# Weights of two feed-forward layers split ahead of use, once a stage

### Which function is being tuned?

```python
# ffn0, after dequantising Wg, Wu [2048, 256] and Wd [256, 2048]
gate, up = xt @ Wg.T, xt @ Wu.T
out = (gelu_tanh(gate) * up) @ Wd.T
# ffn1: combine [T, 32] holds the weights of the chosen experts
g = einsum('th,ehm->etm', xf, gate_w)
u = einsum('th,ehm->etm', xf, up_w)
eo = einsum('etm,emh->eth', silu(g) * u, down_w)
routed = einsum('te,eth->th', combine, eo)
shared = silu(xf @ sh_gate_w) * (xf @ sh_up_w) @ sh_down_w
# the whole
x = x + 0.5 * ffn0(ln(x)); x = x + attn0(ln(x)); x = x + 0.5 * ffn0(ln(x))
x = x + 0.5 * ffn1(ln(x)); x = x + attn1(ln(x)); x = x + 0.5 * ffn1(ln(x))
```

### What does the change do?

`feed_forward` loads and splits its 16 weight tiles during the first chunk and keeps both parts on chip for all four chunks. TensorE's order runs on across the chunk boundaries. In the other three chunks it also carries one step of an expert's weights a turn: SyncE loads 256 KB of raw weights, ScalarE makes the high part, VectorE the low part, and SyncE stores 512 KB to memory. The two feed-forward stages together do 96 such steps. `experts` then loads high and low parts already split, in five blocks of 256 KB beside the routing weights, straight into the tiles that the matmuls read; each block has one buffer, freed by the matmuls. ScalarE makes the high part of the 48-row tail one turn later. Table loads of ScalarE are written by hand: one at the start of each block, two in each chunk of the second attention.

```diff
-def feed_forward(nc, k, tag, rows, w_gu, w_dn, func):
+def feed_forward(nc, k, tag, w_gu, w_dn, func, expert_raw, expert_split):
...
+        gu_high, gu_low = one("gu_high", [P, T0, 2 * HID], F32R), one("gu_low", [P, T0, 2 * HID], F32R)
+        dn_high, dn_low = one("dn_high", [P, T0, HID], F32R), one("dn_low", [P, T0, HID], F32R)
+        ex_raw, ex_split = two("ex_raw", [P, 2, PIECE]), two("ex_split", [P, 2, 2, PIECE], F32R)
...
+                def expert_load(s):
+                    b, before = s % 2, per_run // 2 * run + s // 2
+                    if before:
+                        sp.wait_ge(ex_low_done[b], before)
+                    sp.dma_start(ex_raw[b][:], expert_raw[per_run * run + s]).then_inc(ex_in[b], 16)
+
+                def expert_store(s):
+                    b, before = s % 2, per_run // 2 * run + s // 2
+                    sp.wait_ge(ex_low_done[b], before + 1)
+                    sp.dma_start(expert_split[per_run * run + s], ex_split[b][:].bitcast(F32)).then_inc(ex_stored[b], 16)
...
+                def chunk(c, more=True):
+                    for t in range(2, T0):
+                        gate_up(c, t)
+                        down(c, t - 2)
+                    for t in range(2):
+                        if more:
+                            gate_up(c + 1, t)
+                        down(c, T0 - 2 + t)
...
             @block.scalar
             def _(act):
+                nc.scalar.preload_act_table(func)
...
+                for t in range(3):
+                    split_weights(t)
+                for t in range(T0):
+                    activate(0, t)
+                    if t + 3 < T0:
+                        split_weights(t + 3)
+                    h_high_part(0, t)
+                with act.Fori(1, NCH) as c:
+                    for t in range(T0):
+                        activate(c, t)
+                        expert_high(c, t)
+                        h_high_part(c, t)
...
+                with dve.Fori(1, NCH) as c:
+                    for t in range(T0):
+                        product(c, t)
+                        expert_low(c, t)
+                        h_low_part(c, t)
+                        if t == 0:
+                            add_chunk(c - 1)
+                add_chunk(NCH - 1)
...
-def experts(nc, k, tag, w_gu, w_dn, w_rows):
+def experts(nc, k, tag, w_split, w_rows):
...
+        gu = [sb(f"gu{j}", [P, 2, KT, P], F32R) for j in range(3)]
+        dn = [sb(f"dn{i}", [P, 2, HID], F32R) for i in range(2)]
...
+                def gate_up_piece(j, e, n):
+                    sp.wait_ge(gu_done[j], n)
+                    sp.dma_start(gu[j][:].rearrange("p i k z -> p i (k z)").bitcast(F32), w_split[e, j]
+                                 ).then_inc(gu_in[j], 16)
+
+                def down_piece(i, n):
+                    e = sp.snap(last_expert, min_val=0, max_val=EX - 1)
+                    sp.wait_ge(down_done[i], n)
+                    sp.dma_start(dn[i][:].bitcast(F32), w_split[e, 3 + i]).then_inc(dn_in[i], 16)
...
-                        for j in range(3):
-                            if not alone:
-                                sp.wait_ge(gu_split[j], n)
-                            sp.dma_start(gu_raw[j][:], w_gu[e, j]).then_inc(gu_in[j], 16)
+                        gate_up_piece(0, e, n)
+                        gate_up_piece(1, e, n)
                         if not alone:
-                            sp.wait_ge(w_in, landed)
+                            sp.wait_ge(w_in, 16 * before)
                             sp.wait_ge(weighted[1], n)
                         sp.dma_start(w_all[:, bass.ds(slot, 1)], w_rows[bass.ds(e, 1), c].to_broadcast([P, CH]).unsqueeze(1)
                                      ).then_inc(w_in, 16)
                         if not alone:
-                            sp.wait_ge(dn_in, landed)
-                            sp.wait_ge(dn_split, n)
-                        sp.dma_start(dn_raw[:, bass.ds(slot, 1)], w_dn[bass.ds(e, 1)].rearrange("e p k h -> p e k h")
-                                     ).then_inc(dn_in, 16)
+                            down_piece(0, before)
+                        gate_up_piece(2, e, n)
+                        if not alone:
+                            down_piece(1, before)
+                        sp.reg_mov(last_expert, e)
...
-                    pool.wait_ge(dn_high_done, n + 1)
-                    pool.wait_ge(weighted[1], n + 2)
-                    nc.gpsimd.tensor_tensor(dn_low[:].unsqueeze(1), dn_raw[:, bass.ds(n & 1, 1)],
-                                            dn_high[:].bitcast(F32).unsqueeze(1), ALU.subtract).then_inc(dn_split, 1)
...
-                def turn(n, more):
-                    gates(n, 0)
-                    if more:
-                        gu_high_part(n + 1, 0)
-                        gu_high_part(n + 1, 1)
-                    gates(n, 1)
-                    if more:
-                        gu_high_part(n + 1, 2)
-                    h_high_part(n, 0)
-                    act.wait_ge(dn_in, 16 * n)
-                    act.wait_ge(down_done[1], n)
-                    nc.scalar.activation(dn_high[:].unsqueeze(1), dn_raw[:, bass.ds(n & 1, 1)], ACT.Copy
-                                         ).then_inc(dn_high_done, 1)
-                    h_high_part(n, 1)
+                nc.scalar.preload_act_table(ACT.Silu)
...
+                gates(first, 0)
+                h_high_part(first, 0)
+                gates(first, 1)
+                with act.Fori(first + 1, last + 1) as n:
+                    gates(n, 0)
+                    h_high_part(n - 1, 1)
+                    h_high_part(n, 0)
+                    gates(n, 1)
+                h_high_part(last, 1)
...
-                    if more:
-                        gu_low_part(n + 1, 0)
-                        gu_low_part(n + 1, 1)
+                def turn(n, alone=False, added=None):
+                    if not alone:
+                        h_low_part(n - 1, 1)
                     product(n, 0)
-                    if more:
-                        gu_low_part(n + 1, 2)
-                    product(n, 1)
                     if added:
                         add_chunk(*added)
                     h_low_part(n, 0)
-                    h_low_part(n, 1)
+                    product(n, 1)
```

More of the change, by code:

```diff
@@ L372, in feed_forward, with turn @@
     C0 = NCH * run + 1
[L373 to L378, removed]
+    per_run = (NCH - 1) * T0
+    def turn(c, t):
+        return 1 + (NCH * run + c) * pairs + t // 2
     with ExitStack() as ctx:
[L381 to L385, removed]
+        one = lambda name, shape, dt=F32: ctx.enter_context(nc.sbuf_tensor(f"{name}_{tag}", shape, dt))
+        two = lambda name, shape, dt=F32: [one(f"{name}{i}", shape, dt) for i in range(2)]
+        gu_high, gu_low = one("gu_high", [P, T0, 2 * HID], F32R), one("gu_low", [P, T0, 2 * HID], F32R)
+        dn_high, dn_low = one("dn_high", [P, T0, HID], F32R), one("dn_low", [P, T0, HID], F32R)
+        gu_raw, dn_raw = two("gu_raw", [P, 2 * HID]), two("dn_raw", [P, HID])
+        acted, prod = two("acted", [P, CH]), two("prod", [P, CH])
+        h_high, h_low = two("h_high", [P, CH], F32R), two("h_low", [P, CH], F32R)
+        ex_raw, ex_split = two("ex_raw", [P, 2, PIECE]), two("ex_split", [P, 2, 2, PIECE], F32R)
@@ L386, in feed_forward @@
         y = [k.bank[0], k.bank[1]]
[L387 to L390, removed]
+        gate, up = [k.bank[2 + i] for i in range(2)], [k.bank[4 + i] for i in range(2)]
+        sem, sems = lambda name: k.sem(f"{name}_{kind}"), lambda name: k.sems(f"{name}_{kind}")
@@ L391, in feed_forward @@
+        gu_in, dn_in, weights_high, weights_split = sems("gu_in"), sems("dn_in"), sem("weights_high"), sem("weights_split")
         gu_done, acted_done, prod_done = sems("gu_done"), sems("acted_done"), sems("prod_done")
         h_high_done, h_split, down_done = sems("h_high_done"), sems("h_split"), sems("down_done")
-        y_added = k.sem(f"y_added_{kind}")
+        y_added = sem("y_added")
+        ex_in, ex_high_done, ex_low_done, ex_stored = (sems(name) for name in
+                                                       ("ex_in", "ex_high_done", "ex_low_done", "ex_stored"))
@@ L398, in _ @@
             def _(sp):
[L399 to L411, removed]
+                k.prime(sp, gu_done, acted_done, prod_done, h_high_done, h_split, down_done, y_added)
@@ new lines, in expert_store @@
+                def expert_store(s):
+                    b, before = s % 2, per_run // 2 * run + s // 2
+                    sp.wait_ge(ex_low_done[b], before + 1)
+                    sp.dma_start(expert_split[per_run * run + s], ex_split[b][:].bitcast(F32)).then_inc(ex_stored[b], 16)
+                expert_load(0)
+                expert_load(1)
+                for s in range(per_run):
+                    expert_store(s)
+                    if s + 2 < per_run:
+                        expert_load(s + 2)
@@ L413, in _ @@
```

(119 more changed lines are left out.)

80 lines of the change are left out of this document (42 added, 38 removed).

### Where does the old version spend its time?

The page is one execution under the profiler, slowest core; times in us unless marked ns, Lnnn a source line. Parts: engine busy times, 40 slices in busy tenths (PEclk is TensorE's granted clock), DMA queues, the critical chain, the costliest instruction groups (busy, mean ns, idle before and its releaser), DMA issues. The chain is left out here.

```text
span 3279.3 us, 51583 instructions
## 1 busy us (share of the span) xinstructions
PE 2751.8 (84%) x13056; PEld 2165.7 (66%) x13056; DVE 2139.0 (65%) x2937; ACT 2008.4 (61%) x3911; POOL 1164.8 (36%) x977
## 2 busy tenths in 40 slices
PE   0599979889887999488888879989899894888887
PEld 0477757777775777266666657768687672666665
DVE  9433358678673333588888747657475665888887
ACT  2366647667674665277777556666666552777775
POOL 5344412222233444155555331211313111555554
PEclk9899989999998999699999989999999996999999
DMA  5133211011011332144433220111112000434333
GB/s 161 56 92 92 86 34 37 27 32 34 26 35 56 91 91 69 30 120 123 123 119 121 74 69 26 52 38 35 54 32 63 27 22 27 123 119 122 121 122 113
DMA packets 177671, 237.40 MB, mean 72 GB/s; under 512 B 21405, under 2 KB 111645, under 8 KB 177181
## 3 DMA queue, kind: packets, MB, share of 16 engines
q1 hardware_dynamic: 175456, 230.64, 23.6%
q10 hardware_dynamic: 2176, 6.29, 0.5%
HBM read 227.91 MB, written 8.95 MB: 72 GB/s over the span
## 5 line engine op out<-in xcount | busy, mean ns | idle before, releaser
L615 POOL TENSOR_TENSOR acted_f<-acted_f,w_all_f 128x512 f32<-128x512 f32 x254 | 329.1, 1295 | 527.6 <-ACT acted_f L698 303.8
L735 DVE TENSOR_TENSOR gu_low_f<-gu_raw_f,gu_high_f 128x256 fp32r<-128x256 f32 x381 | 384.6, 1034 | 160.4 <-ACT gu_high_f L689 158.7
L1152 POOL TENSOR_TENSOR wi_low_a<-w_in_a,wi_high_a 128x256 fp32r<-128x256 f32 (+1 forms) x98 | 101.7, 1038 | 525.3 <-ACT wi_high_a L1391 525.3
L1422 ACT ACTIVATE probs_a<-probs_a,minus_peak_a 128x256 f32<-128x256 f32 (+1 forms) x512 | 239.2, 470 | 26.7 <-DVE minus_peak_a L1568 26.7
L1152 POOL TENSOR_TENSOR wo_low_a<-w_out_a,wo_high_a 128x256 fp32r<-128x256 f32 x128 | 120.7, 943 | 352.8 <-ACT wo_high_a L1396 352.8
L512 DVE TENSOR_TENSOR prod_f<-acted_f,banks 128x512 f32<-128x512 f32 x128 | 88.0, 688 | 227.7 <-ACT acted_f L491 227.7
L649 PE MATMUL bank<-h_high_f,dn_high_f 128*128 128x512 f32 x254 | 110.4, 435 | 119.4 <-DVE h_low_f L750 119.4
L640 PE MATMUL banks<-xn_low_f,gu_high_f 128*128 128x512 f32 x508 | 199.2, 392 | 0.0
L639 PE MATMUL banks<-xn_high_f,gu_high_f 128*128 128x512 f32 x508 | 198.9, 392 | 0.0
L641 PE MATMUL banks<-xn_high_f,gu_low_f 128*128 128x512 f32 x508 | 198.4, 391 | 0.0
L417 POOL TENSOR_TENSOR gu_low_f<-gu_raw_f,gu_high_f 128x512 fp32r<-128x512 f32 x128 | 171.7, 1343 | 73.2 <-ACT gu_high_f L481 73.2
(11 more groups left out here) (292 smaller groups left out, 8839.1 us busy)
## 6 DMA issues: line engine op xcount, KB each, us to landing
gu_raw_f<-in_ffn_gu SPq DMA_DIRECT2D x381, 128.0 KB, 2.0
gu_raw_f<-ffn_weights SPq DMA_DIRECT2D x128, 256.0 KB, 2.6
w_all_f<-combine_rows SPq DMA_DIRECT2D x127, 256.0 KB, 3.6
dn_raw_f<-in_ffn_down SPq DMA_DIRECT2D x127, 256.0 KB, 3.5
dn_raw_f<-ffn_weights SPq DMA_DIRECT2D x128, 128.0 KB, 2.0
w_out_a<-in_attn_o SPq DMA_DIRECT2D x128, 128.0 KB, 2.1
w_qk_a<-in_attn_qk SPq DMA_DIRECT2D x64, 256.0 KB, 2.6
w_in_a<-in_attn_q SPq DMA_DIRECT2D x66, 128.0 KB, 2.0
```

Source lines behind the costliest of these rows:

```text
L615: nc.gpsimd.tensor_tensor(acted[i][z].unsqueeze(1), acted[i][z].unsqueeze(1), w_all[z, bass.ds(n & 1, 1)], ALU.mult).then_inc(weighted[i], 1)
L735: nc.vector.tensor_tensor(gu_low[j][:], gu_raw[j][:], gu_high[j][:].bitcast(F32), ALU.subtract).then_inc(gu_split[j], 1)
L1152: nc.gpsimd.tensor_tensor(low, raw, high.bitcast(F32), ALU.subtract).then_inc(done, 1)
L1422: last = nc.scalar.activation(row, row, ACT.Exp, bias=minus_peak[b][:, i, s:s + 1], accum_out=total[b][:, i, s:s + 1])
```

### How long did it take before?

| | before |
|---|---|
| time, median of 3 runs | 3286.71 us (3283.81 to 3290.82) |
| the profiled execution's own time | 3281.14 us |
| its span | 3279.3 us |
| mean granted TensorE clock | 0.956 |
| busy: PE, DVE, ACT, POOL | 84%, 65%, 61%, 36% |
| two feed-forward stages | about 150 to 440 us and 1020 to 1310 us |
| two expert stages | about 1386 to 1864 us and 2787 to 3266 us |
| table loads of ScalarE at the expert gates (L698) | 125, of 1283 ns each |

### What did the forecast say?

The prediction took TensorE to set the pace once the expert weight splitting was gone. Savings of 112 us in expert stages, 16 in feed-forward and 5 from table loads took 3287 to 3154 us, range 3110 to 3225 us.

### What happened to the run time?

The edit saved 5.1% of the run time.

The changed kernel takes 3119.26 us (median of 4 runs, 3117.61 to 3120.87), 0.9492 of the time before (95% interval 0.9475 to 0.9508). Against 3285.26 us, the median of four runs before, that is 166 us less. The profiled execution has a span of 3115.8 us at a mean granted clock of 0.955 (before 3279.3 us, 0.956), so the clock is not where the time went.

What follows compares the result with a forecast made beforehand.

Steps and rivals of the forecast that it cites:

- Expert stages: Both expert stages: TensorE, no longer starved, runs 6.7 us a turn instead of 7.58, saving 112 us over 127 turns.
- The step that failed: Expert turn: with weight splitting and the 1.28 us table load removed, TensorE should set the pace at 6.4 us.
- The work left: Expert turn after the change: VectorE, ScalarE and GpSimd each keep under 3 us.
- The price in traffic: Expert loads: 1.5 MB a turn instead of 0.9, about 240 GB/s, DMA share near 0.8, blocks landing in time.
- The way to a slower time: Expert loads: blocks land in 6.3 us, single buffers bind, 8.0 us a turn, kernel 3320 us; chance of slower 0.07.
- Feed-forward stages: Both feed-forward stages: gaps between chunks go while expert traffic runs beside, some 8 us a stage, 16 in all.
- Table loads ahead of waits elsewhere: ScalarE table loads moved ahead of waits: perhaps 5 us saved.

### Why the time fell, and where the prediction held and missed

The prediction was 3154 us, in a range of 3110 to 3225; measured were 3119 us, 166 us less than before where 133 were forecast. The forecast had three terms.

**Expert stages: 112 us forecast, 132.5 measured.** The forecast said that TensorE is not kept fed, that the split of the expert weights on the other engines goes, and that TensorE then sets the pace at 6.4 us plus slips, 6.7 us a turn. In the middle of a stage it did: 359 matmuls in 82 us are 6.40 us a turn. Averaged over both stages the turn came to 6.62 us, so slips and the ends of a stage cost 0.2 us where 0.3 had been allowed. The turn before was put at 7.58 us, from the middle of a stage, where the whole stage shows 7.66. These two sizes make up the 20 us.

**The step that failed is the one that says why TensorE is fed: that taking the split work away leaves it as the engine that sets the pace.** That step went by how much work is left on each engine, and did not price the order in which ScalarE and VectorE take head and tail, the 128 and the 48 rows of an expert. In the changed kernel TensorE does set the pace, but because the change brings another order as well; to that extent the time that came out was luck. With the weights split ahead and the table loads by hand, but the old order, a turn took 6.96 us and the kernel 3170.6 us. With the changed kernel's tail put back into its own turn it took 7.41 us and 3222.3 us, and with automatic table loads besides 8.69 us and 3399.6 us, more than before the change. Nor did the order do it without the split, at the one placement of the split work that was tried: with table loads by hand the kernel took 3286.1 us, no less than before. On one path through the runs the gain divides as 28 us for the table loads alone (3258.8 us), 88 us for the split added to them (3170.6 us), and 51 us for the order added last (3119.3 us); on another path the order costs 27 us ahead of the split, and gains only once the split work is gone. The work left was also put too low for VectorE: under 3 us a turn was forecast, and about 3.5 measured (44.74 us busy in 82), but this did not hold the turn up.

**The main cause** is thus that a ring which closed once a turn in the expert stages was shortened by taking the split work away and opened by the new order. Before, the next down head waited for the low part of the head's activations; VectorE made that after the tail's product, and the product hangs, through GpSimd's weighing and ScalarE's gate, on the tails' matmuls of the same turn. In the first expert stage (1386 to 1864 us) a matmul waited so in each of the 63 turns (line waited for: us in total, times, longest us):

```profile
PE bank L649 <- DVE h_low_f L750: 59.2, 63, 3.3
```

Once round took 7.54 us in a turn read from the timeline. The split work lengthened this ring by 0.28 us ahead of the tail's product and by 0.52 us in the head's low part, which ran beside GpSimd's low part of the down weights; without it the ring took 6.75 us. A second wait of the down head, for that low part of the down weights, ended only 0.54 us earlier, and it goes with the split too. The order then takes the tail's product out of the way of the head's low part. In the changed kernel that part is done well before it is needed:

```profile
1508.56 0.63 ACT L744 ACTIVATE h_high_f<-prod_f 128x512 fp32r<-128x512 f32 x1 [2.15 <-DVE prod_f L767]
...
1509.22 0.69 DVE L774 TENSOR_TENSOR h_low_f<-prod_f,h_high_f 128x512 fp32r<-128x512 f32 x1 [0.70 <-ACT h_high_f L744]
...
1512.55 0.39 PE L691 MATMUL bank<-h_high_f,dn_f 128*128 128x512 f32 x1
```

The low part ends at 1509.91 us and the down head starts at 1512.55: 2.6 us of slack where before the start came 0.15 us after it.

**The price in traffic was judged well.** Forecast were about 240 GB/s, a DMA share near 0.8 and blocks that still land in time; a window of the first expert stage shows 240 GB/s and 0.78, blocks land in 3.0 to 3.5 us, and in the 63 turns of the first stage TensorE's matmuls waited for one seven times, 5.7 us in all. The way to a slower time, blocks that land after 6.3 us and so hold up the turn, did not come.

**Feed-forward stages: 16 us forecast, 25.7 measured.** The mechanism was the forecast one, the gaps between chunks (three a stage), with the expert work beside it at no cost that the windows show: windows of 41 us held 183 matmuls inside a chunk and 166 or 167 across a boundary, and now hold 182 or 183 throughout, at 192 GB/s. It was mis-sized by the pace: 1152 matmuls at 0.2363 - 0.2253 us are 12.7 us a stage, where 8 had been taken; at the 0.229 us that the forecast put for a fed TensorE they would be 8. Table loads by hand alone gave about 3.3 us of the 13, but add little once the weights stay on chip: with the loads automatic again, and the experts' tail in its own turn, the stages took 264.8 and 264.2 us, against 263.5 and 264.3.

**Table loads ahead of waits elsewhere: 5 us forecast.** This term failed as well. The time outside the four stages did fall by 5.3 us, but with table loads by hand alone it stayed (1753.1 us, 1752.8 before), so that the sum fits here is luck; where the 5.3 us come from is left open. What the table loads are worth lies, as far as the profiled executions show, in the four stages, and depends on what stands beside them: 28 us alone, most of 177 us where the tail is in its own turn. What automatic loads would cost in the changed kernel's own order was not tried.

**The load of the routing weights** is what the chain of waits of the kernel before names most often. Loading it first changed nothing (3290.5 us, ratio 1.0005): in the turn read from the timeline the weights had been issued 10.3 us before GpSimd used them, and what GpSimd followed, by 0.32 us, was the end of ScalarE's gate. The landing that the profile named fits only the load of the next turn, which raises the same counter.

### What carries over to other kernels?

When work is taken off engines that are busy two thirds of the time, follow one turn round: from the matmul that waits, back through each engine's program order to the matmul of the turn before, and add up the terms. The order of two operations on one engine can close such a ring while all engines have slack, and an order that opens one ring can lengthen another as long as the other work is still there. Where a wait has several conditions, the one that the profile names need not be the one that held: move that one alone and see before believing it.

### What did the runs show of the hardware?

A table load took 1283 ns, and the next activation started at once: in the kernel before the activation ahead ended at 1508.05 us, the load ran from 1508.06, and the gate began at 1509.36. The Trainium skill, in "ScalarE: Activation LUTs", What ACT_TABLE_LOAD costs, gives 1283 ns, which agrees, and about 1380 ns of drain with it; here 1.31 us in all passed between the two activations, and the measurement decides.

VectorE's subtraction of two tiles in on-chip memory (SBUF) took 0.69 us alone and twice that beside GpSimd. The tail's low part, before and after (line 753 of the kernel before, then line 777 of the changed one; ns least, median, most):

```profile
L753 DVE TENSOR_TENSOR h_tail_f<-prod_f,h_tail_f x127: 686/687/690, 1395.8 to 3267.1; 48x512 fp32r<-48x512 f32 x127
```

```profile
L777 DVE TENSOR_TENSOR h_tail_f<-prod_f,h_tail_f x127: 686/1358/1771, 1367.0 to 3105.5; 48x512 fp32r<-48x512 f32 x127
```

In the new order it falls beside GpSimd's weighing (in one turn it runs from 1506.44 us for 1.37 us, the weighing from 1505.96 for 1.30), while the head's low part, 1123 ns before (median), is now 692. The Trainium skill, in "SBUF — State Buffer", Who interferes with whom, says that an instruction of VectorE with two inputs in SBUF contends with GpSimd's reads; the trace agrees.
